# Attention kernel: the per-group work of three engines cut into one equal piece per slot, ScalarE's evacuations moved within the slot

**Trace summary.** The page is one execution under the profiler, slowest core; times in us unless marked ns, Lnnn a source line. Parts: engine busy times, 40 slices in busy tenths (PEclk is TensorE's granted clock), DMA queues, the critical chain, the costliest instruction groups (busy, mean ns, idle before and its releaser), DMA issues.

```text
span 1064.9 us, 34351 instructions
## 1 busy us (share of the span) xinstructions
PE 965.5 (91%) x12162; PEld 718.0 (67%) x12162; DVE 786.7 (74%) x1708; ACT 667.6 (63%) x1061; POOL 602.3 (57%) x432
## 2 busy tenths in 40 slices
PE   3389899999999999999999999999999999999852
PEld 2267676777777767777777777777776777776532
DVE  3056687788888887788788888788888787788632
ACT  2236557677766666777766676677666676766541
POOL 4455655567657655567666666566665656564111
PEclk9789999999999999999999999999999999999985
DMA  7776668777877778777767778887777788767342
GB/s 132 145 202 177 176 183 226 204 218 220 224 198 208 209 198 227 212 214 223 213 193 209 210 216 230 219 212 217 212 205 195 202 220 238 209 175 189 82 98 83
DMA packets 149598, 208.29 MB, mean 196 GB/s; under 512 B 33774, under 2 KB 67629, under 8 KB 149550
## 3 DMA queue, kind: packets, MB, share of 16 engines
q1 hardware_dynamic: 149550, 207.64, 72.9%
HBM read 68.19 MB, written 17.83 MB: 81 GB/s over the span
## 4 chain that ended last, share of the span: by engine, by line
PE 69%; DVE 9%; issue 3%; DMA 3%; SPq 3%; ACT 1%; POOL 1%; DVEq 0%; POOLq 0%; ACTq 0%
PE qk_bank L437 13%; PE st_bank L487 12%; PE pv_bank L501 12%; PE s_bank L473 8%; PE misc_bank L544 8%; PE v_bank L452 6%; PE s_bank L476 3%; PE st_bank L490 2%; DVE shift_parts L732 2%; DVE neg_max L725 2%; PE misc_bank L532 2%; DVE shift_parts L734 2%; PE misc_bank L541 1%; DMA recip_all<-recip_dram 1%; DVE o_lo L779 1%
## 5 line engine op out<-in xcount | busy, mean ns | idle before, releaser
L626 ACT ACTIVATE probs<-st_bank,key_bias 128x512 f32<-128x512 f32 x512 | 351.3, 686 | 228.5 <-PE st_bank L490 226.7
L725 DVE TENSOR_REDUCE neg_max<-s_bank 128x4 f32<-128x512 f32 x512 | 348.7, 686 | 128.7 <-PE s_bank L476 127.8
L870 POOL TENSOR_TENSOR rest<-proj,part 128x512 f32<-128x512 f32 x128 | 162.4, 1289 | 135.6 <-DVE part L696 132.5
L501 PE MATMUL pv_bank<-probs,v_aug 128*32 128x128 f32 x4096 | 220.1, 285 | 10.3 <-ACT o_raw L640 8.9
L905 POOL TENSOR_TENSOR o_all<-o_all,recip_all 128x512 f32<-128x512 f32 x64 | 80.6, 1280 | 229.7 <-DMA recip_all<-recip_dram 229.7
L487 PE MATMUL st_bank<-stack_q,stack_k 128*128 128x128 bf16 x2048 | 203.9, 222 | 6.3 <-DMA stack_q<-shift 6.1
L473 PE MATMUL s_bank<-stack_k,stack_q 126*128 126x128 bf16 x2048 | 199.8, 220 | 3.8 <-DMA stack_k<-part 2.3
L876 POOL TENSOR_TENSOR part<-rest,part 128x512 bf16<-128x512 f32 x128 | 170.1, 1350 | 44.8 <-DVE part L700 44.4
L487 PEld LDWEIGHTS st_bank<-stack_q,stack_k 128*128 128x128 bf16 x2048 | 116.0, 98 | 108.5 <-issue 97.4
L473 PEld LDWEIGHTS s_bank<-stack_k,stack_q 126*128 126x128 bf16 x2048 | 142.3, 98 | 5.8 <-issue 5.2
L501 PEld LDWEIGHTS pv_bank<-probs,v_aug 128*32 128x32 f32 x4096 | 82.4, 108 | 86.8 <-issue 36.7
(11 more groups left out here) (89 smaller groups left out, 1873.8 us busy)
## 6 DMA issues: line engine op xcount, KB each, us to landing
stack_q<-part SPq DMA_DIRECT2D x192, 256.0 KB, 4.1
stack_k<-part SPq DMA_DIRECT2D x192, 256.0 KB, 4.2
xT_raw<-xT SPq DMA_DIRECT2D x32, 512.0 KB, 4.3
cT_raw<-cT SPq DMA_DIRECT2D x32, 512.0 KB, 4.2
x_rows<-x SPq DMA_DIRECT2D x32, 512.0 KB, 3.5
o_all<-o_raw SPq DMA_DIRECT2D x128, 128.0 KB, 4.0
recip_all<-recip_dram SPq DMA_DIRECT2D x128, 128.0 KB, 2.9
out<-z SPq DMA_DIRECT2D x32, 512.0 KB, 3.2
```

Source lines behind the costliest of these rows:

```text
L501: mm = pe.matmul(pv_bank[2 * D * j:2 * D * (j + 1), c * P:(c + 1) * P], v_aug[:, b % RING, CH * c + j, :], probs[:, c, j * P:(j + 1) * P], ...
L626: act.activation(probs[:, c, :], st_bank[c % 2][:], ACT.Exp, bias=key_bias[:, b % RING:b % RING + 1], scale=D ** -0.5).then_inc(exp_done, 1)
L725: dve.tensor_reduce(neg_max[:, b % 2, CH * c:CH * c + CH], s_bank[c % 2][:].rearrange("p (h k) -> p h k", k=P), AX.X, ALU.max, negate=True ...
L870: pool.tensor_tensor(rest[:, t, :], proj[tensor][:, t, :], parts[tensor][0][:, t, :], ALU.subtract).then_inc(rest_done, 1)
```

**Old kernel.**

- time, median of 3 runs: 1076.99 us (1076.12 to 1079.72)
- profiled execution, its own time: 1066.61 us
- its span in the trace: 1064.9 us
- granted TensorE clock, mean: 0.971
- TensorE matmul busy: 965.5 us, 91% of the span
- VectorE busy: 786.7 us, 74%
- ScalarE busy: 667.6 us, 63%
- GpSimd busy: 602.3 us, 57%
- chain that ended last: TensorE 69%, VectorE 9%, issue 3%, DMA 3%, ScalarE 1%, GpSimd 1%

**Computes.**

```python
Q = relu(queries @ Wq + bq); K = relu(keys @ Wk + bk); V = relu(values @ Wv + bv)   # 128 x 128 x 256
# split in 16 heads of 16 features
key_masks = sign(abs(sum(K, axis=-1)))
scores = einsum('hbqd,hbkd->hbqk', Q_, K_) / 4
scores = where(key_masks[None, :, None, :] == 0, NEG, scores)
scores = where(tril == 0, NEG, scores)
attn = softmax(scores)
out = einsum('hbqk,hbkd->hbqd', attn, V_)          # heads joined again
out = queries + relu(out @ Wo + bo)
return (out - mean(out)) / (std(out, ddof=1) + 1e-8)
```

**Change tried.** Each engine now handles a single 512-token piece of Q or K ("unit" n - 1) per slot: one first part, one rest, one second part, one third part, with single-piece double buffers. The output scaling (GpSimd), `o_hi` (ScalarE) and `o_lo` (VectorE) are done for one sequence per slot instead of four at once. TensorE keeps its four chunks and its matmuls; `key_sums` moves to chunk 0 of a later slot. On ScalarE, `o_hi`, the evacuation of `pv_bank` and the split of the context move from chunk 0 to chunk 1, the evacuation of the Q/K projection from chunk 2 to chunk 3, and `split_x` to chunk 1 of another slot. VectorE's slot becomes one fixed sequence with the residual at its end. GpSimd's order is rest, third part, a split in two of four slots, scaling. The Q stack is filled one slot earlier. The core of the diff:

```diff
+NORM_AT = ((1, 3), (2, 1), (2, 3), (3, 1))
...
-        proj = [sb(f"proj{j}", [P, KT, GT]) for j in range(2)]
-        rest = sb("rest", [P, KT, GT])
-        parts = [[sb(f"part{m}_{j}", [P, KT, GT], BF16) for m in range(3)] for j in range(2)]
+        proj = [sb(f"proj{j}", [P, GT]) for j in range(2)]
+        rest = [sb(f"rest{j}", [P, GT]) for j in range(2)]
+        parts_q = [[sb(f"q_part{m}_{j}", [P, KT, GT], BF16) for m in range(3)] for j in range(2)]
+        parts_k = [sb(f"k_part{m}", [P, KT, GT], BF16) for m in range(3)]
...
-        o_all = sb("o_all", [P, KT, GT])
-        recip_all = sb("recip_all", [P, KT, GT])
-        o_hi = sb("o_hi", [P, KT, GT], F32R)
-        o_lo = sb("o_lo", [P, KT, GT], F32R)
+        o_all = [sb(f"o_all{j}", [P, KT, GT]) for j in range(2)]
+        recip_all = [sb(f"recip_all{j}", [P, KT, GT]) for j in range(2)]
+        o_hi = [sb(f"o_hi{j}", [P, KT, P], F32R) for j in range(2)]
+        o_lo = [sb(f"o_lo{j}", [P, KT, P], F32R) for j in range(2)]
...
+        shift_t = misc_bank[:].bitcast(BF16)[0:2 * NH, 0:P]
+        key_sum = misc_bank[:, P:P + G]
...
-                wait(sp, part3_done, s.at(2 * (2 * g + tensor + 1), 8), True)
+                wait(sp, part3_done, s.seqs(G * g + 2 * tensor + 2), True)
...
-                if r == 1 and s.has((n - 5) // G, NG):
-                    fill_stack(s, (n - 5) // G, 0)
...
+                if r == 0 and s.has((n - 4) // G, NG):
+                    fill_stack(s, (n - 4) // G, 0)
...
+            def project_out(s):
+
+                b = s.n - LW
+                wait(pe, o_lo_done, s.seqs(b + 1))
+                if s.has(s.n - LB - 1, NB):
+                    wait(pe, shift_done, s.seqs(s.n - LB))
+                if s.n % G == 1 and s.has((s.n - 5) // G, NG):
+                    wait(pe, key_bias_done, s.at(2 * ((s.n - 5) // G + 1), 4))
+                dst = misc_bank[:, 0:H]
+                pe.matmul(dst, ones_bf[:], bias_parts[:, H:2 * H], start=True, stop=False)
+                for j in range(6):
+                    k, (a, m) = j // 3, splits[j % 3]
+                    mm = pe.matmul(dst, (o_hi, o_lo)[a][b % 2][:, k, :], (w_hi, w_lo)[m][3][:, k, :],
+                                   start=False, stop=(j == 5))
+                mm.then_inc(wo_ready, 1)
...
+                    if c == 0:
+                        if s.has(n - 1 - LW, NB):
+                            wait(pe, z_done, s.seqs(n - LW))
+                        if r == 1 and s.has((n - 5) // G, NG):
+                            key_sums(s, (n - 5) // G)
+                        if s.has(n - LB - 1, NB):
+                            transpose_shift(s)
+                    if c == 2 and s.has(n - LW, NB):
+                        project_out(s)
                     if c == 3 and s.has(n - LV, NB):
                         project_v(s)
-                    g = (n - 4) // G
-                    if c == 3 and r == 0 and s.has(g, NG):
-
-                        wait(pe, part1_done, s.at(2 * g + 2, 4))
-                        misc_free(s, "shift")
-                        misc_free(s, "rows")
-                        for b in range(G):
-                            for t in range(KT):
-                                mm = pe.matmul(misc_bank[:, b:b + 1], parts[1][0][:, t, tok(b)], ones_bf[:, 0:1],
-                                               start=(t == 0), stop=(t == KT - 1))
-                        mm.then_inc(ksum_ready, 1)
-
-                    b, cc = (n - LC, c - 1) if c >= 1 else (n - LC - 1, NC - 1)
+                    b, done = (n - LC, c - 1) if c >= 1 else (n - LC - 1, NC - 1)
                     if s.has(b, NB):
-                        weighted_v(s, b, cc)
+                        weighted_v(s, b, done)
...
-                    g = (n - 16) // G
-                    if c == 0 and r == 0 and s.has(g, NG):
-                        wait(act, mult_done, s.at(2 * (g + 1), 4))
-                        wait(act, wo_ready, s.seqs(G * g))
-                        act.activation(o_hi[:], o_all[:], ACT.Copy).then_inc(o_hi_done, 1)
+                    b = n - LW
+                    if c == 1 and s.has(b, NB):
+                        wait(act, mult_done, s.seqs(b + 1))
+                        wait(act, wo_ready, s.seqs(b - 1))
+                        act.activation(o_hi[b % 2][:], o_all[b // G % 2][:, :, tok(b)], ACT.Copy).then_inc(o_hi_done, 1)
                     b = n - LC - 1
-                    if c == 0 and s.has(b, NB):
+                    if c == 1 and s.has(b, NB):
                         g = b // G
                         wait(act, pv_ready, s.chunks(NC * (b + 1)))
                         if b % G == 0:
@@ -639,7 +647,7 @@
                             wait(act, num_in, s.at(16 * CH * (g - 1), 32 * CH))
                         act.activation(o_raw[g % 2][:, :, tok(b)], pv_bank[:].rearrange("p (c t) -> p c t", c=NC),
                                        ACT.Copy).then_inc(o_evac, 1)
-                    if c == 0 and r == 1 and s.has(n // G, NG):
+                    if c == 1 and r == 1 and s.has(n // G, NG):
                         split_c(n // G, s)
                     b = n - 1 - LV
                     if c == 1 and b % 2 == 1 and s.has(b, NB):
@@ -648,20 +656,19 @@
                         act.activation(v_aug[:, (b - 1) % RING:(b - 1) % RING + 2, :, 0:D],
                                        v_bank[:].rearrange("p (b h d) -> p b h d", b=2, d=D),
                                        ACT.Relu).then_inc(v_evac, 1)
-                    if c == 2 and s.has(n, NB):
-                        g, t, tensor = n // G, r % 2, r // 2
+                    if c == 3 and s.has(n, NB):
+                        g, tensor, t = unit(n)
                         wait(act, qk_ready, s.seqs(n + 1))
-                        if t == 0:
-                            wait(act, part1_done, s.at(2 * (g - 1) + tensor + 1, 4))
-                            wait(act, rest_done, s.at(2 * (2 * (g - 1) + tensor + 1), 8))
-                        act.activation(proj[tensor][:, t, :], qk_bank[:], ACT.Relu,
+                        wait(act, part1_done, s.seqs(n - 1))
+                        wait(act, rest_done, s.seqs(n - 1))
+                        act.activation(proj[n % 2][:], qk_bank[:], ACT.Relu,
                                        bias=bias_qk[:, tensor, t:t + 1]).then_inc(qk_evac, 1)
                     g = n // G + 1
-                    if c == 3 and r == 1 and s.has(g, NG):
+                    if c == 1 and r == 3 and s.has(g, NG):
                         split_x(g, s)
                     g = (n - 21) // G
-                    if c % 2 == 1 and r in (1, 2) and s.has(g, NG):
-                        j = 2 * (r - 1) + c // 2
+                    if (r, c) in NORM_AT and s.has(g, NG):
+                        j = NORM_AT.index((r, c))
                         wait(act, scale_done, s.groups(g + 1))
                         act.activation(z[g % 2][:, j, :], z[g % 2][:, j, :], ACT.Identity,
                                        bias=neg_mean_rstd[:, j:j + 1], scale=rstd[:, j:j + 1]).then_inc(norm_done, 1)
...
+            def first_part(s):
+                u = s.n - 1
+                g, tensor, t = unit(u)
+                wait(dve, qk_evac, s.seqs(u + 1))
+                if t == 0:
+                    dmas, old = 16 * STACK_DMAS[tensor], g - (1 if tensor else 2)
+                    wait(dve, stack_in[tensor][old % 2], s.at(dmas * (old // 2 + 1), dmas))
+                    if tensor == 1:
+                        wait(dve, ksum_ready, s.groups(g))
+                dve.tensor_copy(part(g, tensor, 0)[:, t, :], proj[u % 2][:]).then_inc(part1_done, 1)
+
+            def second_part(s):
+                u = s.n - 1
+                g, tensor, t = unit(u)
+                wait(dve, rest_done, s.seqs(u + 1))
+                dve.tensor_copy(part(g, tensor, 1)[:, t, :], rest[u % 2][:]).then_inc(part2_done, 1)
...
+            def out_rest(s):
+                b = s.n - LW
+                wait(dve, o_hi_done, s.seqs(b + 1))
+                dve.tensor_tensor(o_lo[b % 2][:], o_all[b // G % 2][:, :, tok(b)], o_hi[b % 2][:].bitcast(F32),
+                                  ALU.subtract).then_inc(o_lo_done, 1)
...
+                scored, shifted = s.has(n - LB, NB), s.has(n - LB - 1, NB)
+                if r == 0 and s.has((n - 20) // G, NG):
+                    variance(s, (n - 20) // G)
+                if s.has(n - 1, NB):
+                    first_part(s)
+                if scored:
+                    row_max(s, 0)
+                if shifted:
+                    shift_rows(s)
+                if scored:
+                    row_max(s, 1)
+                if s.has(n - 1, NB):
+                    second_part(s)
+                if s.has(n - LW, NB):
+                    out_rest(s)
+                if r == 1 and s.has((n - 5) // G, NG):
+                    key_masks(s, (n - 5) // G)
+                if r == 1 and s.has((n - 21) // G, NG):
```

(150 more changed lines are left out.)

135 lines of the change are left out of this document (24 added, 111 removed).

**After the run.** The kernel now needs 5.8% more time.

The changed kernel takes 1138.26 us (median of 4 runs, 1134.28 to 1141.15) against 1076.55 us for the kernel before in the same runs: ratio 1.0577, 95% interval 1.0522 to 1.0631, slower. The profiled execution has a span of 1132.6 us, against 1064.9.

The account below looks back on a forecast made before the run. The prediction took TensorE to bound the steady part; 128 us of waits for the evacuation less about 33 us given back made net +95 us, 1077 + 95 = 1172 us, range 1105 to 1215 us.

Parts of the forecast that it names:

- The main cause: ScalarE's evacuation of pv_bank, moved behind chunk 1's exponential and o_hi, makes TensorE wait in every slot: +128 us.
- The wait per slot: TensorE ahead of pv_bank: bank free near 509.8, 1.0 us after TensorE wants it, for each of 128 sequences.
- The guess of 0.4 us for o_hi: ScalarE, chunk 1: o_hi for one sequence estimated at 0.3 to 0.6 us, say 0.4, ahead of the evacuation.
- 0.1 us of handing over: Between ScalarE's evacuation and TensorE's use of pv_bank: an estimated 0.1 us added to the wait.
- What the finer pieces give back: TensorE's waits ahead of the output projection and at the start shrink, about 33 us in all.
- the wait ahead of the output projection: TensorE waited 22.7 us there before the change; the finer pieces were to give this back.
- at the start: Start of the kernel: first parts ready sooner, an estimated 10 us more given back.
- VectorE's longer path to o_lo should hide inside the same wait: VectorE's longer path to o_lo should be covered by TensorE's wait for the evacuation; no size of its own given.
- The way to the other side: ScalarE's new order lets exponentials run far enough ahead to hide the wait: near 1055 us; faster by over 0.3%: 0.08.

**Why the prediction was right, and where its sum was off.**

The prediction was 1172 us, 1105 to 1215, slower; measured were 1138.26 us, ratio 1.0577 (1.0522 to 1.0631).

**The main cause, as predicted.** On ScalarE the evacuation of the single `pv_bank` was moved from chunk 0 to chunk 1, behind the exponential of that chunk and a new small o_hi; TensorE must have the bank free in its own chunk 1, and that exponential needs scores which TensorE computes in the same chunk. So every slot gets a wait that nothing can run ahead of. In the changed kernel TensorE waited 85.2 us ahead of `pv_bank`, against 9.7 before, 75.5 us more, and the span grew by 67.7 us, all of it in the first 112 steady slots, each 0.60 us longer. Moving the evacuation alone in the kernel before made it 3.6% slower (1107.99 us against 1069.57). In the changed kernel it was the wait that TensorE met, but not the only one: put back alone it returned only 23 of 62 us by the medians, 16 by the ratios (1114.92 us, ratio 1.0431, 1.0343 to 1.0519).

**The wait per slot: said 1.0 us, measured 0.67 us in the mean.** This term was mis-sized, in two steps. The prediction added whole durations, exponential, o_hi and evacuation, 0.68 + 0.4 + 0.60 us, from a start that it read in one slot. In a slot of the changed kernel TensorE lost 0.65 us. ScalarE's instructions overlap at their ends: o_hi started 0.59 us after the exponential and the evacuation 0.30 us after o_hi (a 0.41 us instruction), so that all three were over 1.48 us after the first began, 0.2 us less. And the exponential began 0.50 us after the chunk's first matmul, not 0.65 as in the slot that the prediction read, because there the evacuation itself had stood in its way. The guess of 0.4 us for o_hi was good (407 ns), and so was 0.1 us of handing over. The Trainium skill, ScalarE: Activation LUTs, section What ACT_TABLE_LOAD costs, says that back-to-back activations overlap by about 93 ns and that one with immediate scale and bias takes 186 ns and 0.833 ns per element; by that o_hi with 256 elements is an estimated 399 ns. The trace agrees with both within 0.02 us: overlaps of 0.10 and 0.11 us, and 407 ns.

**What the finer pieces give back: said 33 us, measured about 8, and elsewhere.** 22.7 us were to come from the wait ahead of the output projection; it fell only to 16.8. 10 us were to come at the start; the first residual, an instruction of VectorE that each slot has once, came at 125.4 us against 125.5, so nothing did. What was given back was smaller and inside the slot: 75.5 us more of wait made the span only 67.7 us longer, about 8 us in all. Gone is the wait for VectorE's shift parts ahead of their transposition, 11.4 us before and not among TensorE's waits after; smaller waits grew against it. Both terms were too large in size and of opposite sign, and their errors partly cancelled: 128 - 33 = 95 us against about 76 - 8 = 68 us. That the forecast came as near as 3% is in part luck.

**"VectorE's longer path to o_lo should hide inside the same wait": right, and hiding is all it did.** With the evacuation, the place of the reciprocals' store on the DMA queue and VectorE's small steps all put back, the kernel still took 1099.03 us, and TensorE waited 63.6 us for o_lo ahead of the output projection: o_lo is now needed in every slot, and it stands behind GpSimd's rest and VectorE's second part. With TensorE's output projection moved one chunk later besides, its V projection one chunk earlier, and every finer piece left as it was, that wait fell to 16.1 us and the kernel took 1050.07 us, ratio 0.9849 (0.9786 to 0.9912). So the finer pieces as such need not cost anything, though what they are worth apart from the new order of TensorE's projections wasn't measured. The change made more than one chain longer than TensorE's slot (the evacuation, the shift rows' DMA, o_lo), and a shorter one shows only when the longer is gone.

**The way to the other side** was that ScalarE would run far enough ahead to hide the wait. It did not: in the changed kernel it stood idle 1.12 us for TensorE's scores just before that exponential.

**What the prediction did not see.** Two more delays under the first: the DMA queue issued the reciprocals' store behind four loads and VectorE's reciprocals moved a slot part later, which made the shift rows' DMA late once the evacuation was back (43.5 us of TensorE's wait; 17 us of time came back with the store first); and VectorE's small steps stood where GpSimd was at work. Put back besides, the small steps took that wait from 27.5 to 2.9 us, but no time came back (1099.03 us against 1098.11), since the wait for o_lo grew instead. Put back with the evacuation left late, the store and the small steps together gave 11 us by the medians and 4 by the ratios, whose intervals overlap (1127.15 us, ratio 1.0535, 1.048 to 1.059).

**What to carry to other kernels.**

When an instruction moves within an engine's order, look for the other engine's first use of what it frees, and walk the loop once around: what the moved instruction now stands behind, and whether that needs something from the engine that waits. Price such a wait by the distances between starts in the trace, not by the sum of durations. And where work is cut finer, ask of each piece when in the slot its reader needs it: a steady loop shows only its longest chain, so a fix of one wait returns the distance to the next chain, here 16 to 23 of 62 us, and a piece that seems free may be the next one.

**What the runs showed of the hardware.**

- Some of VectorE's small instructions between SBUF tiles are held while GpSimd works. `neg_mean_rstd`, four elements per partition, in the changed kernel and when it was moved to a stretch in which GpSimd was idle (busy us, mean ns, idle before):

```profile
L773 DVE SCALAR_TENSOR_TENSOR neg_mean_rstd<-mean_var,rstd 128x4 f32<-128x4 f32 x32 | 56.0, 1749 | 1.1
```

```profile
L773 DVE SCALAR_TENSOR_TENSOR neg_mean_rstd<-mean_var,rstd 128x4 f32<-128x4 f32 x32 | 5.2, 162 | 1.1
```

  In the changed kernel 27 of the 32 began while a GpSimd instruction ran; they took 2042 ns in the mean, and each ended within 0.06 us of that instruction. The other five took 162 ns. `std_eps` took 990 ns beside GpSimd and 164 alone, `den_ok` 1154 and 190, in the same run. A reciprocal with four elements kept its 178 ns beside the same GpSimd instruction, and the row maxima, which read PSUM, their 0.68 us. In the kernel before, `neg_mean_rstd` was held too, 756 ns in the mean. The Trainium skill, GPSIMD Engine Reference, section Specifications, says that GpSimd's SBUF interfaces are shared with VectorE, with contention for instructions with two SBUF inputs or in a two-port mode. The trace agrees for `neg_mean_rstd`, which has two such inputs, and shows how long; `std_eps` and `den_ok` have one, and that they ran in a two-port mode no run here shows.
- Larger ones are held too: o_lo, 128x256, took 417 ns where GpSimd was idle at its start. When it was moved ahead of the second part, 31 of its 128 began while GpSimd was at work, and took 971 ns in the mean.
